# A causal attention and top-2 expert kernel: expert tiles in waves of 13, 8 and 18 where they came in waves of 17 and 22

**Trace summary.** The page is one execution under the profiler, slowest core; times in us unless marked ns, Lnnn a source line. Parts: engine busy times, 40 slices in busy tenths (PEclk is TensorE's granted clock), DMA queues, the critical chain, the costliest instruction groups (busy, mean ns, idle before and its releaser), DMA issues.

```text
span 256.0 us, 9363 instructions
## 1 busy us (share of the span) xinstructions
PE 231.1 (90%) x3248; PEld 190.8 (75%) x3248; DVE 171.6 (67%) x709; ACT 172.7 (67%) x331; POOL 179.3 (70%) x188
## 2 busy tenths in 40 slices
PE   7899999999999999999999877799563999999993
PEld 3676776777677777777777655698563999999992
DVE  5894557887877877976858796698252556656551
ACT  2488987987877988798787633685242676766640
POOL 5687558569988989989979878468574445455455
PEclk9999999999999999999999997999999799999999
DMA  5799999999992000000000005769251688767310
GB/s 134 215 267 330 356 338 329 341 345 319 313 317 58 14 22 26 12 13 24 13 14 24 24 31 154 194 150 300 71 165 43 169 243 227 191 186 207 122 35 8
DMA packets 31710, 40.61 MB, mean 159 GB/s; under 512 B 3586, under 2 KB 24484, under 8 KB 31664
## 3 DMA queue, kind: packets, MB, share of 16 engines
q1 hardware_dynamic: 29392, 35.76, 47.6%
q0 software_dynamic: 2272, 4.25, 4.9%
HBM read 17.98 MB, written 22.48 MB: 158 GB/s over the span
## 4 chain that ended last, share of the span: by engine, by line
PE 80%; ACT 6%; issue 5%; DVE 4%; another core or an unknown queue 2%; POOL 2%; ACTq 0%; POOLq 0%
PE sc L1272 34%; PE av L1272 24%; PE p L1272 19%; ACT scores L499 4%; PE p L1275 3%; POOL out L729 1%; ACT hT L616 1%; POOL scores L664 1%; ACT xw L603 1%; DVE u_sb L863 1%; ACT xwT L598 0%; ACTq L616 0%; DVE oT L879 0%; DVE ahead L931 0%
## 5 line engine op out<-in xcount | busy, mean ns | idle before, releaser
L499 ACT ACTIVATE scores<-sc 128x1792 f32<-128x1792 f32 (+1 forms) x48 | 76.5, 1593 | 29.5 <-PE sc L1272 29.1
L664 POOL TENSOR_TENSOR scores<-scores,causal 128x768 f32<-128x768 f32 (+1 forms) x48 | 78.6, 1644 | 19.9 <-ACT scores L499 19.6
L729 POOL DMA_INDIRECT out<-y_sb,xr x39 | 38.1, 977 | 32.6 <-issue 25.1
L1272 PEld LDWEIGHTS sc<-q_sb,k_sb 32*128 32x128 f32 x1024 | 42.5, 188 | 21.8 <-ACT scores L499 14.6
L1272 PE MATMUL sc<-q_sb,k_sb 32*128 32x64 f32 (+3 forms) x1024 | 52.7, 326 | 4.6 <-ACT scores L499 3.6
L616 ACT ACTIVATE hT<-sc,b_sb 128x128 f32<-128x128 f32 x92 | 28.0, 367 | 23.3 <-PE sc L1272 16.1
L1272 PE MATMUL sc<-xwT,w_t 128*128 128x128 f32 x312 | 42.5, 280 | 0.0
L1272 PE MATMUL av<-scores,v_ext 128*32 128x256 f32 (+3 forms) x1024 | 39.1, 304 | 2.3 <-issue 1.2
L690 POOL DMA_INDIRECT expert_rows<-rows,slot_i x32 | 32.5, 1017 | 11.9 <-issue 4.8
L1272 PEld LDWEIGHTS sc<-xwT,w_t 128*128 128x128 f32 x312 | 38.7, 195 | 0.4
L1195 DVE TENSOR_SCALAR hT<-sc,b_sb 128x128 f32<-128x128 f32 x64 | 19.5, 346 | 27.2 <-PE sc L1272 20.2
(11 more groups left out here) (197 smaller groups left out, 333.9 us busy)
## 6 DMA issues: line engine op xcount, KB each, us to landing
expert_rows<-pad_rows SPq DMA_DIRECT2D x11, 1572.0 KB, 19.7
w_t<-in_L_ffn_w SPq DMA_DIRECT2D x39, 256.0 KB
xr<-expert_rows SPq DMA_DIRECT2D x39, 65.5 KB, 2.6
rows<-in_L_attn_hidden_states SPq DMA_DIRECT2D x16, 128.0 KB, 2.8
out<-y_sb,xr POOLq DMA_INDIRECT x39
b_sb<-in_L_ffn_b SPq DMA_DIRECT2D x1, 512.0 KB, 5.8
expert_rows<-rows,slot_i POOLq DMA_INDIRECT x32
wk_sb<-in_L_attn_Wk SPq DMA_DIRECT2D x1, 128.0 KB, 2.6
```

Source lines behind the costliest of these rows:

```text
L499: nc.scalar.activation(unit(b, u)[:, :, :], sc[:, :, 0:WIDTH[u]], ACT.Square, scale=Q_SCALE).then_inc(squared, 1)
L664: nc.gpsimd.tensor_tensor(own, own, not_after(own), ALU.mult).then_inc(masked, 1)
L729: nc.gpsimd.indirect_dma_start(out=out.rearrange("b l d -> (b l) d"), out_offset=bass.IndirectOffsetOnAxis(ap=xr[t % XR][:, IDCOL:IDCOL + ...
L1272: return nc.tensor.matmul(o, lhsT=l, rhs=r, start=start, stop=stop)
```

**Timings so far.**

| what | value |
|---|---|
| time, median of 3 (lowest to highest) | 259.43 us (258.78 to 259.72) |
| profiled execution: its own time | 257.79 us |
| profiled execution: span | 256.0 us |
| PE busy | 231.1 us (90%) |
| POOL busy | 179.3 us (70%) |
| ACT busy | 172.7 us (67%) |
| DVE busy | 171.6 us (67%) |

**Task.**

```python
def step(carry, inp):                         # attention by chunks of 64
    S, z = carry
    pq, pk, qi, ki, vi = inp                  # pq, pk: outer squares of q and k
    A = jnp.einsum('bhcf,bhsf->bhcs', qi, ki) ** 2 * mask
    o = (inter_o + A @ vi) / (inter_z + A.sum(-1) + EPS)[..., None]
...
x = x + attention(layernorm(x)) @ Wo
logits = layernorm(x) @ gate_w + gate_b       # 8 experts
topk_s, topk_i = top_k(softmax(logits), 2)
for i in range(8):
    wi = wf[:, i:i + 1]                       # the score, 0 where not chosen
    h = relu(xf * wi @ w1[i] + b1[i])
    y = h @ w2[i] + b2[i]
    out = where(wi > 0, y, out)
x = x + out
```

**Modification.**

- The waves have 13, 8 and 18 tiles, for the first five, seven and eight pairs; there are three tables, each with its own counter of scattered rows. The first is computed in the last period of the pipeline; the second and third between tiles 4 to 6 and 11 to 13.
- All tables share one place in a PSUM bank next to the small operands of routing.
- The routing of pair 6 (`LAST - 1`) moves ahead of the tiles on DVE; the last pair's moves to steps 7 to 10.
- PE takes the first transposes and the first two up products between pieces of the last sequence's attention; the transposes of tiles 0 and 1 get places of their own.
- ACT alone does Relu for tiles 0 to 4, 6, 8, 10 and 12.
- POOL's order of early sums, scatters and results is written out.
- `left` (before: `first_left`) is done after each of the first two tables.

```diff
-    EARLY = NP - 2
-    WAVE = EARLY * PT - (E - 1)
-    LENGTH = (WAVE, TILES - WAVE)
+    EARLY = (NP - 3, NP - 1)
+    START = [0] + [pairs * PT - (E - 1) for pairs in EARLY]
+    LENGTH = [end - start for start, end in zip(START, START[1:] + [TILES])]
...
         def alone(t):
-            return t % 2 == 0 and t < WAVE - 3
+            return t in (1, 3) or t % 2 == 0 and t < 14
...                                              # SyncE: loads
             e = experts(sp, 0)
-            row = loaded(sp, row_i[0][0:1, 0:WAVE], E * REGION)
-            for t in range(2):
+            for t in range(W1):
                 load_w1(t, e[t])
-            sp.wait_ge(rows_out[0], 16 * EARLY * PT)
-            for t in range(WAVE):
+            row = loaded(sp, row_i[0][0:1, 0:LENGTH[0]], E * REGION)
+            sp.wait_ge(rows_out[0], 16 * EARLY[0] * PT)
+            for t in range(SECOND):
                 load_rows(t, row[t])
...
+            e = e + experts(sp, 1)
+            row = row + loaded(sp, row_i[1][0:1, 0:LENGTH[1]], E * REGION)
+            load_w1(SECOND - 1, e[SECOND - 1])
+            sp.wait_ge(rows_out[1], 16 * (EARLY[1] - EARLY[0]) * PT)
+            for t in range(SECOND, THIRD):
+                load_rows(t, row[t])
+            for t in range(SECOND, THIRD):
+                load_w1(t, e[t])
+            e = e + experts(sp, 2)
...                                              # ScalarE
-            place_v(Z)
-            for u in range(NU):
-                square(Z, u)
+            place_v(Z)
             e = experts(act, 0)
+            square(Z, 0)
             normalise(0)
             normalise(1)
+            square(Z, 1)
             copy_xwT(0)
             copy_xwT(1)
             normalise(2)
+            square(Z, 2)
+            exponent(LAST - 1)
...
-                if t in (1, 5):
-                    exponent(LAST - 1 if t == 1 else LAST)
-                if t == WAVE - 3:
-                    e = e + experts(act, 1)
+                if t == 8:
+                    exponent(LAST)
+                if t + 3 in START:
+                    e = e + experts(act, START.index(t + 3))
...                                              # GpSimd
+            early_y(0, e[0])
+            pool.wait_ge(av_done, NB)
+            scatter(NB - 5, [0])
+            early_y(1, e[1])
+            early_y(2, e[2])
+            scatter(NB - 5, [1])
+            early_y(3, e[3])
+            scatter(A, [0])
+            early_y(4, e[4])
+            scatter(A, [1])
+            scatter(B, [0])
+            send_result(0)
+            scatter(B, [1])
+            norm2_root(LAST)
+            early_y(5, e[5])
+            send_result(1)
...
+            for t in range(3, 8):
+                send_result(t)
+            scatter(C, [0])
+            scatter(C, [1])
+            scatter(Z, [0])
+            scatter(Z, [1])
+            for t in range(8, TILES):
                 send_result(t)
...                                              # VectorE: the last period
+                if p == PERIODS[-1]:
+                    first_counts(table)
+                    tiles_before(table)
                 if tail is not None:
                     residual(tail)
                     norm2_stats(tail)
                 if new is not None:
                     part_k(new)
+                if p == PERIODS[-1]:
+                    tiles_passed(table)
+                    tiles_packed(table)
+                    table_done(table, 0, tile_row)
...                                              # VectorE: ahead of the tiles
             divide(C)
-            first_left(first)
+            e = experts(dve, 0)
+            route_logits(LAST - 1)
             residual(C)
             norm2_stats(C)
-            e = experts(dve, 0)
+            route_ahead(LAST - 1)
+            route_best(LAST - 1)
+            route_sum(LAST - 1)
+            route_score(LAST - 1)
+            route_onehot(LAST - 1)
             spread(Z)
+            route_place(LAST - 1)
+            route_taken(LAST - 1)
+            route_rows(LAST - 1)
             divide(Z)
...                                              # VectorE: between tiles
+                if t == 3:
+                    residual(Z)
+                    norm2_stats(Z)
+                if t == 4:
+                    later_counts(table, 1)
+                    tiles_before(table)
+                if t == 5:
+                    tiles_passed(table)
+                if t == 6:
+                    tiles_packed(table)
+                    table_done(table, 1, tile_row_b)
+                if t == 7:
+                    dve.wait_ge(slots_ready, LAST)
+                    route_logits(LAST)
...
+                if t == 11:
+                    later_counts(table, 2)
...                                              # TensorE
-            score(Z, 1)
-            score(Z, 2)
-            weigh_first(Z)
-            project_o(C)
-            weigh_second(Z)
...
+            score(Z, 1)
             e = experts(pe, 0)
-            pe.wait_ge(left_ready, 1)
             transpose_xw(0)
             transpose_xw(1)
-            for t in range(TILES):
+            weigh_unit0(Z)
+            score(Z, 2)
+            project_o(C)
+            pe.wait_ge(masked, NU * Z + 2)
+            weigh_piece(Z, 1, *both[0])
+            transpose_xw(2)
+            go_up(0)
+            go_up(1)
+            weigh_second(Z)
+            transpose_xw(3)
+            for t in range(2, TILES):
                 go_up(t)
+                if t == 2:
+                    prefix(LAST - 1)
+                if t == 4:
+                    project_o(Z)
+                if t == 10:
+                    prefix(LAST)
...
```

More of the change, by code:

```diff
@@ L174, in attention_moe_kernel @@
         passed = sb("passed", [1, WIDE, E])
-        row_i = [sb(f"row_i{w}", [1, WIDE], i32) for w in range(2)]
-        expert_i = [sb(f"expert_i{w}", [1, WORDS], i32) for w in range(2)]
+        row_i = [sb(f"row_i{w}", [1, WIDE], i32) for w in range(3)]
+        expert_i = [sb(f"expert_i{w}", [1, WORDS], i32) for w in range(3)]
         upto_w = sb("upto_w", [1, E + 1])
@@ L180, in attention_moe_kernel @@
         step_b = sb("step_b", [1, E])
+        used = sb("used", [1, E + 1])
         tile_row_b = sb("tile_row_b", [1, WIDE])
@@ L195, in attention_moe_kernel @@
         values_in = [bank[:, 0:NK * VW].rearrange("p (c d) -> p c d", c=NK) for bank in (av, p5)]
-        projected = [bank[:, 0:NTK * DE].rearrange("p (j d) -> p j d", j=NTK) for bank in (av, p5)]
+        projected = [bank[:, 0:NTK * DE].rearrange("p (j d) -> p j d", j=NTK) for bank in (av, p5, p7)]
         def output_bank(b):
-            return projected[0 if b < NB - TAIL else 1]
+            return projected[0 if b < NB - TAIL else 1 if b < Z else 2]
         den, rden = [p7[:, 448 + 32 * i:480 + 32 * i].rearrange("p (n r) -> p n r", r=2) for i in range(2)]
@@ L234, in small @@
         def small(k):
-            return smalls[0 if k < EARLY else 1]
+            return smalls[0 if k < LAST else 1]
         def counted(k):
-            bank, at = (av, NTK * DE) if k < EARLY - 1 else (p6, 0) if k < EARLY else (p7, NTK * DE)
+            bank, at = (av, NTK * DE) if k < LAST - 2 else (p6, 0) if k == LAST - 2 else (p5, NTK * DE) if k < LAST else (p7, NTK * DE)
             return bank[:, at:at + (PT + 1) * E]
@@ L248, in attention_moe_kernel, with xw_bank @@
         up_bank = [[sc[:, 0, :], sc[:, 1, :]], [sc[:, 2, :], sc[:, 3, :]]]
-        xw_bank = p6[:, :]
+        def xw_bank(t):
+            return p6[:, P:2 * P] if t == 1 else p6[:, 0:P]
         down_bank = [av[:, :], p5[:, :]]
@@ L310, in attention_moe_kernel @@
         slots_ready = sem("slots_ready")
-        rows_out = [sem(f"rows_out{w}") for w in range(2)]
+        rows_out = [sem(f"rows_out{w}") for w in range(3)]
         table_step = sem("table_step")
         left_ready = sem("left_ready")
-        table_ready = [sem(f"table_ready{w}") for w in range(2)]
+        table_ready = [sem(f"table_ready{w}") for w in range(3)]
         xr_in = [sem(f"xr_in{i}") for i in range(XR)]
@@ L450, in load_rows @@
                 sp.dma_start(xr[t % XR][:, :], region[bass.ds(row, P), :]).then_inc(xr_in[t % XR], 16)
+            FIRST, SECOND, THIRD = START
             e = experts(sp, 0)
-            row = loaded(sp, row_i[0][0:1, 0:WAVE], E * REGION)
-            for t in range(2):
+            for t in range(W1):
                 load_w1(t, e[t])
-            sp.wait_ge(rows_out[0], 16 * EARLY * PT)
-            for t in range(WAVE):
+            row = loaded(sp, row_i[0][0:1, 0:LENGTH[0]], E * REGION)
+            sp.wait_ge(rows_out[0], 16 * EARLY[0] * PT)
+            for t in range(SECOND):
                 load_rows(t, row[t])
-                if t in (1, 2, 4, 6):
-                    load_w1(t // 2 + 2, e[t // 2 + 2])
-            for t in range(W1, WAVE):
+            for t in range(W1, SECOND - 1):
                 load_w1(t, e[t])
```

(157 more changed lines are left out.)

11 lines of the change are left out of this document (4 added, 7 removed).

**Effect.** The kernel now needs 0.6% less time.

| | before | after |
|---|---|---|
| time, median of 19 runs each | 258.69 us | 257.32 us |
| ratio, 95% interval | 1 | 0.994 (0.9921 to 0.9959) |
| profiled execution: its own time | 257.79 us | 257.26 us |
| profiled execution: span | 256.0 us | 255.5 us |
| PE / POOL busy | 231.1 / 179.3 us | 232.4 / 179.2 us |

What follows compares the result with a forecast made beforehand. TensorE was taken to bound the kernel where it has work, so the change could win idle time ahead of that: -3.6 - 0.6 - 1.5 - 2.5 + 1 = -7.2 us, predicting 252.0 us, range 246 to 257.

Steps and rivals of the forecast that it cites:

- The last gap is the seam between the waves: TensorE's wait up to 198.6 us, after the second table is done at 193.3 us; three waves take back 3.6 us.
- the slow clock: TensorE's granted clock drops to 0.87 in the last window before 200 us; 0.6 us taken back.
- No releaser that the change touches: Other 5.7 us of TensorE idle time, 180 to 200 us; trace names no releaser the change touches; 1.5 us counted.
- The end of the attention: TensorE waits 2.48 us for a square, 1.14 us for a mask; transposes and two up products take back 2.5 us.
- The first table in a full period: First table moves into a full pipeline period on VectorE and can hold up keys and divisions; 1 us lost.
- The strongest way to the other side: VectorE finishes two tables late, each seam costs some 3.6 us, ending near 262 us; slower overall was given 0.11.

**Why the prediction was wrong.**

The forecast was 252.0 us, the measured time 257.3 us against 258.7 us before, a gain of 0.6%. The direction was right, and most of the gain didn't come. (The sum of -7.2 us, taken from the 259.4 us then measured, gives 252.2 us.)

The main cause is that the change moves GpSimd's indirect transfers about but leaves them back to back, and such a run delays the signals of matmuls that are done. With four or six issued 1.3 us apart, ScalarE and VectorE stood idle 2.4 to 3.7 us at a time beside finished matmuls and, behind the two longer holes, went on at one moment; TensorE then ran out of work, and behind these two holes went on at about half clock. The lead of 4.7 us that the changed kernel had at tile 6 shrank to 0.6 us at tile 17. Two runs show the cause. With one small multiply put between the transfers of the changed kernel, it took 253.2 us on a chip where the kernel before took 259.4 us and the changed one, by the ratio of 0.994, would have taken some 257.8 us. With twelve late results sent in three groups of four, and nothing added, it took 266.0 us; by its profile TensorE loses some 4.4 us behind the first two groups, and another 3.3 us are the queue of results at the end.

The steps of the prediction:

- **"The last gap is the seam between the waves", 3.6 us: wrong, and the step that failed.** The prediction took TensorE's last gap before 200 us for a wait for the second wave's table. These 3.56 us, up to 198.58 us in the kernel before, were a wait of TensorE for `xwT`, a copy on ScalarE of a tile in the first wave: TensorE was at tiles 13 and 14 there, and the second wave begins at tile 17, whose up product came at 208.05 us. The table done at 193.3 us was near in time, not a giver. A gap of 3.85 us stands at 198.86 us after the change too. With the transfers of the kernel before spaced out, its waves and tables untouched, TensorE was busy 30.4 instead of 23.2 us of the 33 us up to 208 us (the kernel took 256.9 us against 259.4 us, as later holds took most of the lead back). The 0.6 us for the slow clock went with it: the mean clock from 160 to 205 us fell from 0.96 to 0.85.
- **"No releaser that the change touches", 1.5 of 5.7 us: the reading was the clue, not a remainder.** In the rest of TensorE's idle time from 180 to 200 us the prediction found no giver and counted little. ScalarE and VectorE idle together there while GpSimd works and nothing is named (except from 185 to 190 us, with 1.1 us of that idle time, where both were busy 3.5 of five us): that was the held signal. And the change does touch it, since it reorders all the scatters and results around it. It took the first runs away and made new ones: three scatters with result 0 among them, results 3 to 6, and the last four scatters with two results; the idle time from 160 to 205 us is 11.22 us before and 11.08 us after.
- **The end of the attention, 2.5 us: right in mechanism, too small.** The waits of 2.48 us for a square and 1.14 us for a mask are gone (0.36 us for a mask stay elsewhere), the first tile starts 5.2 us sooner, and tile 6, by which TensorE has done the same work in both kernels, 4.7 us sooner. By the windows, TensorE's idle time from 140 to 160 us falls by 1.83 us and its clock there rises from 0.91 to 1.00; the sum took the idle time alone and left out the clock.
- **The first table in a full period, 1 us lost: near in size, another place.** The period isn't delayed. Behind it TensorE waits 1.40 us up to 145.13 us for `onehot`, as `left`, which prepares the next table, stands ahead of the routing on VectorE for 1.7 us.
- **A term that was missing: VectorE's order.** At tile 10 TensorE comes to the last pair's prefix sums before VectorE has done that pair's routing. With the holds taken away by spacing, TensorE still waits 4.6 us there; with these sums one tile later and nothing else changed, the kernel took 255.7 us, some 2 us less.
- **The strongest way to the other side, two late tables and 262 us: did not happen.** The second table was ready 18.5 us ahead of its first tile's up product, the third at 202.06 us, with its rows loading from 203.84 us and the first tile's transpose copied at 213.4 us. No tile waited for either.

**What to carry to other kernels.**

A gap near an event isn't caused by it: count the tiles to see which one is due, before a gap is put down to the start of a wave. Where two engines go on at the same instant although the matmuls they wait for ended at different times, and the profile names no giver, look at what a third engine issued until just before. On GpSimd, put the arithmetic that is due anyway between indirect transfers, and send each result as it comes rather than in groups; leaving "as soon as ready" makes runs wherever several are ready at once. Here a multiply of 0.42 us between transfers, work that nothing needed, gained some 4.6 us in all. Results kept back also queue at the kernel's end: seven took 8.6 us to send.

**What the runs showed of the hardware.**

In these traces the signals of finished matmuls come late while GpSimd issues indirect transfers without arithmetic or waiting between them. Four with starts some 1.3 us apart (0.30 us between them) held ScalarE's copy for 3.6 us; three in a row left VectorE idle for 2.98 us (up to 181.18 us, the kernel with the later prefix sums); at 1.61 us apart without a pause, as in the kernels with the multiply, the same copies waited 0.7 to 1.3 us, and TensorE idled 1.9 us of ten (200 to 210 us, the changed kernel with the multiply); and in the changed kernel itself, from 206.8 to 214.4 us, with results 1.9 us apart, the copies wait 0.15 us or nothing. The ends of matmuls are modelled in the profile, so the length of a hold isn't exact; that both consumers go on within 0.03 us of each other, and that grouping alone starts the last tile some 4.4 us later, doesn't hang on that. Nor does the order: TensorE had begun later matmuls of its queue while the copies of earlier ones still waited. Whether it is GpSimd itself, its writing of the descriptors, or the path of the signals that holds them wasn't tried and stays open.

The price of a hole is more than its length. After the idle 5.6 us before 185.32 us the granted clock was 0.50, the lower of TensorE's two levels (1.2 of 2.4 GHz), and a group of eight matmuls took 1.91 us instead of 1.06 (in the grouped kernel, behind the wait of 1.75 us that ends at 240.68 us, the clock stayed at 1.00):

```profile
187.70 1.91 PE L1313 MATMUL sc<-xwT,w_t 128*128 128x128 f32 x8
...
193.06 1.06 PE L1313 MATMUL sc<-xwT,w_t 128*128 128x128 f32 x8
```

The Trainium skill, "TensorE: Matmul & The Clock Gate", section "What's actually happening", has these two states, cold at 1.2 GHz and warm at 2.4 GHz, and says that the throttled one is the default and that activity releases it. The trace agrees, with 0.50 from 185 to 190 us and 0.90 in the five us after.
